# A state-space layer in two stages: the output products are spread between the transposes of x, y's halves get waits of their own, and a copy of the dt chain moves

## The diff under test

In the first stage, ScalarE's `cum_rows_out` moves from behind the copies of the next tile's x to the middle of `high(n + 1, "k")`, `cum_columns` follows ahead of `x_high`, and `chunk_decays` comes ahead of `high(n + 1, "r")`. In the second stage the transpose of B gets columns of its own in `g_ps` (`b_ps`) instead of a share of `turn_ps[0]`; the output product of the first chunk is split at its fourth block of eight and raises `half_done` at each half, so that y's high and low copies of the second chunk wait on one half each; projection 2 comes ahead of the output product; the B transposes and chunk products follow projection 3; the output pieces of the second chunk stand behind projections 5, 7 and 8, and `z_part(n, 1)` behind projection 6. The programs of ScalarE and VectorE are reordered to match (`z_tanh` 1, `z_gate` 1, `y_high`, `y_low`, `finish`).

```diff
--- before.py
+++ after.py
@@ -367,13 +367,15 @@
                     act.wait_ge(turned, n * KD + k + 1)
                     nc.scalar.activation(xt[:, k, 1:T + 1], ps_t[k % 2][:, :], ACT.Copy).then_inc(xt_done, 1)
 
-            def high(n, w, first_tile=False):
+            def high(n, w, first_tile=False, between={}):
                 base = KD * "kr".index(w)
                 if not first_tile:
                     act.wait_ge(k_done if w == "k" else r_done, n * KD)
                 for k in range(KD):
                     act.wait_ge(mixed_done, n * 2 * KD + base + k + 1)
                     nc.scalar.activation(x_hi[w][:, k, :], mixed[:, k, :], ACT.Copy).then_inc(hi_done, 1)
+                    if k in between:
+                        between[k]()
 
             def tanh_gate(n, c, first=False):
                 act.wait_ge(f2_done, n * C + c + 1)
@@ -459,17 +461,18 @@
                         dt_exp(n, first_tile)
                 if not last_tile:
                     columns(n + 1)
-                    high(n + 1, "k")
+                    high(n + 1, "k", between={1: lambda: cum_rows_out(n)})
+                else:
+                    cum_rows_out(n)
+                cum_columns(n, first_tile)
+                if not last_tile:
                     x_high(n + 1)
-                cum_rows_out(n)
                 tanh_gate(n, 0, first_tile)
                 tanh_gate(n, 1, first_tile)
-                cum_columns(n, first_tile)
+                chunk_decays(n)
                 if not last_tile:
                     high(n + 1, "r")
-                    chunk_decays(n)
                 else:
-                    chunk_decays(n)
                     tanh_gate(n, 2)
                     tanh_gate(n, 3)
                     tail_decays(n)
@@ -892,6 +895,7 @@
         diag_ps = ps("diag_ps")
         state_ps = ps("state_ps")
         pair_ps = [turn_ps[0][:, 0:T], turn_ps[1][:, 0:T]]
+        b_ps = g_ps[:, T:2 * T]
         z_ps = [state_ps, off_ps, proj_ps[0], proj_ps[1]]
         out_ps = [off_ps, diag_ps]
 
@@ -904,7 +908,7 @@
             pair_done b_copied g_done gm_done xd_done xdd_done skip_done
             relu_done exp_done lm_done z_done tz_done gz_done
             off_done st_done diag_done decayed state_set part_off part_sum sum_done y_done sq_done rms_step
-            y_turned yhi_done ylo_done out_done o_mult o_done
+            y_turned yhi_done ylo_done half_done out_done o_mult o_done
             pool_passed sp_passed""".split()
         S = {n: sem(n) for n in names}
 
@@ -1134,21 +1138,22 @@
                 nc.scalar.activation(xd[:, c, :], x_tok[:, c, :], ACT.Square, accum_out=ssq[:, c:c + 1])\
                     .then_inc(S["sq_done"], 1)
 
-            def y_high(n, c):
-                for r in range(2):
+            def y_high(n, c, halves=(0, 1)):
+                for r in halves:
 
                     act.wait_ge(S["y_turned"], n * 4 + 2 * c + r + 1)
-                    if c and r == 0:
-                        act.wait_ge(S["out_done"], n * C + c)
+                    if c:
+                        act.wait_ge(S["half_done"], n * 2 + r + 1)
                     nc.scalar.activation(y_hi[:, 4 * r:4 * r + 4, :],
                                          turn_ps[r][:, :].rearrange("p (j t) -> p j t", t=P), ACT.Copy)\
                         .then_inc(S["yhi_done"], 1)
 
             def b_copy(n, first_tile):
                 act.wait_ge(S["pair_done"], n * (XT + 1) + 1)
+                act.wait_ge(S["g_done"], n + 1)
                 if not first_tile:
                     act.wait_ge(S["st_done"], 4 * n)
-                nc.scalar.activation(b_tok[:, :, :], pair_ps[0].rearrange("p (c d) -> p c d", d=P), ACT.Copy)\
+                nc.scalar.activation(b_tok[:, :, :], b_ps.rearrange("p (c d) -> p c d", d=P), ACT.Copy)\
                     .then_inc(S["b_copied"], 1)
 
             def body(n, first_tile, last_tile):
@@ -1165,19 +1170,21 @@
                 conv_tanh(n, 1, first_tile)
                 conv_in(n, 2, first_tile)
                 if not first_tile:
-                    y_high(n - 1, 1)
+                    y_high(n - 1, 1, [0])
                 conv_in(n, 3, first_tile)
                 conv_tanh(n, 2, first_tile)
                 b_copy(n, first_tile)
                 decay(n, 4)
                 conv_in(n, 4, first_tile)
                 conv_tanh(n, 3, first_tile)
+                if not first_tile:
+                    y_high(n - 1, 1, [1])
                 for q in range(4, 10):
                     if q > 4:
                         conv_in(n, q, first_tile)
                     if q < 7:
                         decay(n, q + 1)
-                    if q == 7:
+                    if q == 6:
                         z_tanh(n, 1, first_tile)
                     conv_tanh(n, q, first_tile)
                 z_tanh(n, 2, first_tile)
@@ -1282,6 +1289,7 @@
 
             def mask_g(n, first_tile):
                 dve.wait_ge(S["g_done"], n + 1)
+                dve.wait_ge(S["b_copied"], n + 1)
                 if not first_tile:
                     dve.wait_ge(S["lm_done"], 4 * n)
                 nc.vector.tensor_tensor(gm[:, :, :], g_ps[:, 0:T].rearrange("p (c l) -> p c l", l=P),
@@ -1307,7 +1315,10 @@
             def finish(n, c):
 
                 dve.wait_ge(S["rest_loaded"], 32 * (n + 1))
-                dve.wait_ge(S["out_done"], n * C + c + 1)
+                if c:
+                    dve.wait_ge(S["out_done"], n + 1)
+                else:
+                    dve.wait_ge(S["half_done"], 2 * (n + 1))
                 dve.wait_ge(S["rms_step"], n * 4 + 2 * c + 2)
                 nc.vector.scalar_tensor_tensor(gate[:, c, :], out_ps[c][:, :], rms[:, c, 1:2], gate[:, c, :],
                                                ALU.mult, ALU.mult).then_inc(S["o_mult"], 1)
@@ -1351,20 +1362,21 @@
                 conv_taps(n, 2, [out(1)])
                 if not first_tile:
                     y_low(n - 1, 1, 0)
-                    y_low(n - 1, 1, 1)
-                    finish(n - 1, 0)
                 conv_taps(n, 3, [out(2)])
                 mask_g(n, first_tile)
                 conv_taps(n, 4, [out(3)])
                 mask(n, 0)
+                if not first_tile:
+                    y_low(n - 1, 1, 1)
+                    finish(n - 1, 0)
                 conv_taps(n, 5, [xdt(0), out(4)])
                 mask(n, 1)
                 conv_taps(n, 6, [xdt(1), out(5)])
+                z_gate(n, 1)
                 conv_taps(n, 7, [xdt(2), out(6)])
-                z_gate(n, 1)
+                conv_taps(n, 8, [xdt(3), out(7)])
                 if not first_tile:
                     finish(n - 1, 1)
-                conv_taps(n, 8, [xdt(3), out(7)])
                 conv_taps(n, 9, [xdt(4), out(8)])
                 from_before(n, 0, first_tile)
                 conv_out(n, 9, first_tile)
@@ -1423,28 +1435,24 @@
                         lambda k: w_lo[:, k, lo:lo + P], lambda k: x_hi[:, k, :], lambda k: x_lo[:, k, :])\
                     .then_inc(S["proj_done"], 1)
 
-            def pair(i, src):
+            def pair(to, src):
 
                 for c in range(C):
-                    last = nc.tensor.transpose(pair_ps[i][:, c * P:(c + 1) * P], src[:, c * P:(c + 1) * P],
+                    last = nc.tensor.transpose(to[:, c * P:(c + 1) * P], src[:, c * P:(c + 1) * P],
                                                ident[:, :])
                 last.then_inc(S["pair_done"], 1)
 
             def x_pair(n, j, first_tile):
                 pe.wait_ge(S["conv_done"], n * NT + j + 3)
-                if j == 0:
-                    pe.wait_ge(S["b_copied"], n + 1)
-                elif j == 1:
+                if j < 2:
                     if not first_tile:
-                        pe.wait_ge(S["ylo_done"], 4 * n)
+                        pe.wait_ge(S["ylo_done"], 4 * n - 1 + j)
                 else:
                     pe.wait_ge(S["skip_done"], n * XT + j - 1)
-                pair(j % 2, act_x[:, j % 2, :])
-
-            def chunk_products(n, first_tile):
+                pair(pair_ps[j % 2], act_x[:, j % 2, :])
+
+            def chunk_products(n):
                 pe.wait_ge(S["conv_done"], n * NT + 2)
-                if not first_tile:
-                    pe.wait_ge(S["gm_done"], n)
                 for c in range(C):
                     tok = slice(c * P, (c + 1) * P)
                     last = nc.tensor.matmul(g_ps[:, tok], bt[:, tok], ct[:, tok], start=True, stop=True)
@@ -1518,7 +1526,11 @@
                     pe.wait_ge(S["part_sum" if c else "part_off"], 4 * (n + 1))
                 last = product(out_ps[c][:, :], blocks, XT, lambda j: y_hi[:, j, :], lambda j: y_lo[:, j, :],
                                lambda j: wo_hi[:, j, :], lambda j: wo_lo[:, j, :])
-                if blocks[-1] == XT - 1:
+                if c == 0 and blocks[-1] == XT // 2 - 1:
+                    last.then_inc(S["half_done"], 1)
```

(55 more changed lines are left out.)

## What the kernel has to compute

```python
xn = _layernorm(x, axis=-1)
s = _L0_attn_ref(xn, ...)                  # state-space block
g = _silu(_L0_ffn_ref(xn, ...))            # sigmoid(xr @ W_r) * (square(relu(xk @ W_k)) @ W_v)
x = x + s * g
```

```python
zxbcdt = u @ W_in                          # z, xBC and dt
dt = softplus(zxbcdt[..., -NHEADS:] + dt_bias)
xBC = silu(conv1d(xBC, conv_w, 4 taps, causal) + conv_b)
x, B, C = split(xBC)                       # 1024, 128 and 128 wide; 16 heads of 64
y = ssd(x * dt, -exp(A_log) * dt, B, C) + x * D
y = y * silu(z)
y = y * rsqrt(mean(y * y) + EPS) * norm_w
return y @ W_out
```

## Baseline

| what | value |
|---|---|
| median of 3 runs | 2668.63 us |
| profiled execution: own time / span | 2664.22 us / 2662.5 us |
| TensorE (PE) busy | 2481.2 us, 93% |
| VectorE (DVE) busy | 1975.7 us, 74% |
| ScalarE (ACT) busy | 1423.9 us, 53% |
| GpSimd (POOL) busy | 867.2 us, 33% |
| DMA, mean over the span | 88 GB/s |

### Its profile

How to read it: one execution, slowest core, us unless ns; L and a number is a source line. 1 busy time by engine, 2 the same in 40 slices (tenths; PEclk the granted TensorE clock), 3 DMA queues, 4 the chain that set the end, 5 groups by cost and what they waited for, 6 DMA issues and landing times.

```text
span 2662.5 us, 45914 instructions
## 1 busy us (share of the span) xinstructions
PE 2481.2 (93%) x13776; PEld 2036.0 (76%) x13776; DVE 1975.7 (74%) x3869; ACT 1423.9 (53%) x3211; POOL 867.2 (33%) x868
## 2 busy tenths in 40 slices
PE   6899998989967999999999999999999999999998
PEld 4676776767756888788888788888878888877886
DVE  4766767677657777787778787778788778788776
ACT  4544454444446555555555555556555556555553
POOL 2323323232212332334332334333334433233433
PEclk8999999999988999999999999999999999999999
DMA  5232322223133222222222222322232322222220
GB/s 184 89 109 82 112 74 110 84 86 112 66 115 103 87 72 72 84 99 85 93 72 72 80 96 88 98 72 72 72 104 80 100 77 72 72 96 88 90 72 32
DMA packets 137962, 234.86 MB, mean 88 GB/s; under 512 B 19152, under 2 KB 61136, under 8 KB 137424
## 3 DMA queue, kind: packets, MB, share of 16 engines
q1 hardware_dynamic: 137936, 234.54, 25.8%
HBM read 164.22 MB, written 70.29 MB: 88 GB/s over the span
## 4 chain that ended last, share of the span: by engine, by line
PE 40%; DVE 16%; issue 7%; ACT 5%; POOL 1%; ACTq 0%; DVEq 0%; DMA 0%; SPq 0%; POOLq 0%
PE s_proj L1412 15%; PE s_off_ps L1412 7%; DVE ahead_w_in_raw L1227 6%; PE s_diag_ps L1498 6%; PE s_state_ps L1412 3%; PE s_off_ps L1474 3%; PE s_state_ps L1482 3%; ACT ahead_w_in_raw L1090 3%; DVE ahead_w_in_raw L1264 2%; PE s_turn L1511 2%; DVE s_x_tok L1268 2%; ACT ahead_w_in_raw L1115 2%; DVE ahead_w_in_raw L1297 1%; DVE ahead_w_in_raw L1243 1%; DVE ahead_w_in_raw L1261 1%
## 5 line engine op out<-in xcount | busy, mean ns | idle before, releaser
L1227 DVE SCALAR_TENSOR_TENSOR ahead_w_in_raw<-s_proj,ahead_taps,ahead_w_in_raw 128x256 f32<-128x256 f32 x960 | 460.9, 480 | 211.9 <-ACT ahead_w_in_raw L1090 204.8
L1412 PE MATMUL s_proj<-s_x_hi,s_w_hi 128*128 128x260 f32 x1280 | 383.3, 299 | 26.5 <-DVE s_w_lo L1273 19.8
L1412 PE MATMUL s_proj<-s_x_lo,s_w_hi 128*128 128x260 f32 x1280 | 363.8, 284 | 0.0
L1412 PE MATMUL s_proj<-s_x_hi,s_w_lo 128*128 128x260 f32 x1280 | 362.2, 283 | 0.0
L1115 ACT ACTIVATE ahead_w_in_raw<-ahead_w_in_raw,s_cum 128x128 f32<-128x128 f32 x1024 | 324.9, 390 | 37.5 <-DMA ahead_w_in_raw<-cum_rows 37.5
L1046 POOL TENSOR_TENSOR s_gate<-s_gate,s_residual 128x512 f32<-128x512 f32 x64 | 82.1, 1283 | 750.8 <-DVE s_gate L1312 750.8
L1498 PEld LDWEIGHTS s_diag_ps<-ahead_w_in_raw 128*128 128x128 f32 x2048 | 248.7, 192 | 61.2 <-issue 61.2
L1103 ACT ACTIVATE ahead_w_in_raw<-ahead_w_in_raw 128x256 f32<-128x256 f32 x320 | 131.9, 412 | 299.8 <-DVE ahead_w_in_raw L1227 296.3
L1412 PEld LDWEIGHTS s_proj<-s_x_hi,s_w_hi 128*128 128x128 f32 x1280 | 243.2, 190 | 30.7 <-DVE s_w_lo L1273 20.3
L1090 ACT ACTIVATE ahead_w_in_raw<-s_proj,ahead_tap_bias,ahead_taps 128x256 f32<-128x256 f32 x320 | 177.5, 555 | 161.2 <-PE s_proj L1412 161.2
L1011 POOL TENSOR_TENSOR s_state<-s_state,s_dec 128x512 f32<-128x512 f32 x128 | 144.6, 1130 | 358.1 <-PE s_off_ps L1474 358.1
(11 more groups left out here) (193 smaller groups left out, 6286.1 us busy)
## 6 DMA issues: line engine op xcount, KB each, us to landing
ahead_w_in_raw<-cum_rows SPq DMA_DIRECT2D x128, 512.0 KB, 3.7
s_xh<-xh_cols SPq DMA_DIRECT2D x32, 520.0 KB, 4.6
s_xl<-xl_cols SPq DMA_DIRECT2D x32, 520.0 KB, 5.7
f_u<-in_L_attn_u SPq DMA_DIRECT2D x16, 1024.0 KB, 5.4
xh_cols<-f_xs_hi SPq DMA_DIRECT2D x16, 1024.0 KB, 4.5
xl_cols<-f_xs_lo SPq DMA_DIRECT2D x16, 1024.0 KB, 7.0
s_gate<-gate_rows SPq DMA_DIRECT2D x32, 512.0 KB, 4.1
s_residual<-in_L_attn_u SPq DMA_DIRECT2D x32, 512.0 KB, 5.0
```

Source lines behind the costliest of these rows:

```text
L1227: nc.vector.scalar_tensor_tensor(acc[:, q % 2, :], proj_ps[q % 2][:, t + 1:t + 1 + T], taps[:, j, t:t + 1], acc[:, q % 2, :], ALU.mult, AL ...
L1412: last = nc.tensor.matmul(out, a(k), b(k), start=(k == 0 and j == 0), stop=(k == blocks - 1 and j == 2))
```

## Measured

New time over old: 0.9644, so faster.

The changed kernel takes 2572.89 us (median of 4 runs, 2570.72 to 2573.90) against 2668.57 us before: a ratio of 0.9644, 95% interval 0.9627 to 0.9660. That is 95.7 us less; the forecast was 2565 us, range 2525 to 2615.

The account below looks back on a forecast made before the run. Both stages were taken as bound by TensorE, with the change acting on its waits. Savings of 51 + 30 + 29 = 110 us, less a little for new waits, gave 2565 us, 8 times in 10 between 2525 and 2615.

Parts of the forecast that it names:

- The wait goes as a whole: First stage: TensorE's 3.43 us idle per tile before the dt chain's transposes vanishes entirely, 3.43 x 15 = 51 us.
- The clock comes back: First stage: granted clock of 0.92 and 0.96 recovers once the idle stretch goes; 2 us per tile counted, 30 us.
- The second stage gives half of its 58 us of named waits: Second stage: TensorE's two named waits, 1.86 us per tile, offer at most 58 us; half counted, 29 us.
- new waits: Second stage: the finer chains may bring waits of their own; half counted, and the 110 us sum lowered a little.
- the chain through y's low part: Second stage: half an output product, y's high copy, its low part, next product; may bring waits, no separate size.
- The way to the other side: Second stage: second half's output product waits for y's low part, 167 us added against 81 gained, about 2755 us; slower: 0.06.

## Looking back

### Why the prediction was right, and where a term was off

The main cause of the measured 95.7 us is the dt chain's copy in the first stage. ScalarE used to copy the cumulated sums out behind four copies of the next tile's x, and TensorE stood 3.43 us per tile for it. With the first stage's edits alone the kernel took 2581.39 us against 2668.2: 86.8 us, nine tenths of the gain. The steps of the forecast, one by one:

- **The wait goes as a whole.** It was priced at 3.43 x 15 = 51 us. Between the first and the last transposes of that chain TensorE's idle time fell from 52.4 to 4.3 us: 48.1 us for the 14 stalls that lie there, and the fifteenth, just ahead of them, was 3.45 us long. So this term was right to within 1 us. The copy now starts 0.03 us after the sums end (at 403.26) and is over 2.3 us before TensorE goes on to its transposes (406.14). The columns' copies had to move with it: with the rows' copy alone moved, the kernel took 2591.97 us, 19 us more than with both, since the next matmul of the chain then waited 0.93 us per tile. The forecast had not looked at this second link.
- **The clock comes back.** It was priced at 2 us per tile, 30 us. TensorE's busy time in that stage fell by 33.7 us with the same matmuls, and the mean granted clock rose from 0.94 to 1.00. Windows of one tile before the change show where it was lost (length, busy by engine, granted clock, DMA share, GB/s):

```profile
447.00:450.00 3.00, 3.00 (x17) 2.34 (x16) 3.00 (x4) 1.16 (x2) 0.77 (x1) 1.00 0.57 221
450.00:454.00 4.00, 0.72 (x4) 0.24 (x2) 2.73 (x5) 3.13 (x7) 1.81 (x2) 1.00 0.00 0
454.00:457.00 3.00, 2.84 (x10) 2.36 (x11) 2.39 (x2) 1.31 (x5) 3.00 (x3) 0.56 0.05 11
457.00:460.00 3.00, 3.00 (x14) 2.45 (x13) 2.96 (x5) 1.27 (x2) 0.24 (x1) 0.87 0.49 182
460.00:465.00 5.00, 5.00 (x23) 4.00 (x22) 4.59 (x9) 1.48 (x4) 0.61 (x2) 1.00 0.84 311
```

Full clock up to the stall, which lies in the second line (TensorE busy 0.72 of 4 us), then 0.56 and 0.87, then 1.00 again: after the stall the engine spent some time at the lower of its two levels, 1.2 instead of 2.4 GHz. With an idle stretch of 0.93 us in each tile the clock stayed at 1.00. So a stall cost 3.44 us by itself and 2.2 us more by the clock (48.1 us in 14 stalls, 33.7 us in 15 tiles). The Trainium skill, "TensorE: Matmul & The Clock Gate", Part 1, names half rate as the state of an array that has been idle; this case's trace agrees with 0.56 and 0.87 behind 3.43 us of idle time.
- **The second stage gives half of its 58 us of named waits.** The 58 us are TensorE's waits before the transposes of x (1.18 us per tile) and before the off product, the one that reads the state (0.68), over 31 tiles. This is the term that was mis-sized: 29 us counted, 8.5 measured (2581.39 us with the old second stage, 2572.89 with the new; 7.3 us by the traces of the two). The expected part happened: the transposes of x waited 0.16 us per tile instead of 1.18, and the off product's wait for the z gate (0.68) is no longer among TensorE's named waits. What the forecast allowed for in words, new waits, ate nearly all of it, and it looked for them in the wrong place. It named the chain through y's low part; that wait came, but at 0.45 us per tile. The larger one, 1.05 us per tile, was the off product's for the state, and it came over the DMA queue: the finish of the output now stands later (1.69 us ahead of the first diagonal products, where it had been 4.66), so the output store starts later; the sync engine waits for the store's end before it goes on, and the next tile's cumulated rows are loaded 3.46 us after their place is free instead of 0.52; ScalarE waits for them (4.6 us per tile, 1.2 before), its last z tanh stands behind that wait, and z gate, state and off product follow. Loading those rows ahead of the store brought 40.1 us (2532.83 us); the same edit with the old second stage brought nothing (2582.38 against 2581.39). So the cause of the missing gain is shown, and it is one that the change itself made.
- **The way to the other side**, a wait of 3.4 us with its loss of clock in each tile of the second stage, did not come about: between 1300 and 2400 us no wait of TensorE was longer than 1.8 us, and the stage's mean granted clock was 1.00. In the whole stage it fell only twice, to 0.83 over ten microseconds, behind waits for the state of 1.61 and 1.83 us.

The total was close, 2565 us forecast and 2572.89 measured, because the two terms of the first stage, which carry most of the sum, were right within 6 us (81 counted, 86.8 measured). The second stage's term was 20 us too large (29 counted, 8.5 measured). That the forecast missed by only 8 us is partly luck: the first stage gave 6 us more than counted, and the forecast had kept back 6 us of its sum of 110 for new waits; together they hid 12 of the 20 us.

### What to carry to other kernels

Price an idle stretch of TensorE by its length and by what the granted clock shows after it, and look for the next link of the same chain before counting the gain: here 48 us of idle time carried 34 us of lost clock with it, and one copy moved without its successors left 19 us behind. When work is put later on one engine, follow what hangs on it through every engine that runs in order, the one that issues DMAs included: a store whose end is waited for holds all loads behind it, and these may feed an engine that the change never touched.

### What the runs showed of the hardware

An idle stretch of TensorE of 0.93 us in each 42 us tile left the granted clock at 1.00, one of 3.43 us brought windows of 0.56 and 0.87 behind it. Between the two the outcome was mixed: in the second stage of the changed kernel a wait of 1.61 us and one of 1.83 us were followed by ten microseconds at 0.83, while behind another of 1.61 us (until 1574.67) the clock stayed at 1.00. So the length of an idle stretch alone did not decide it.

ScalarE's instructions ran in the order of its program: the last z product had ended at 1456.33, and its tanh ran only at 1457.83, 1.50 us later, behind decays that had waited for a DMA. The Trainium skill, "PSUM — Partial Sum Buffer", section "Engine vs sequencer instructions", calls ScalarE's queue a strict FIFO, and the trace agrees by these 1.50 us.
